# Projection with halves of heads as row tiles, both rotary tables in one VectorE product, and the values' bias added after attention

### What is the reference?

```python
def rope(Y):                       # Y: heads x tokens x 16
    theta = BASE ** (-2.0 * jnp.arange(d // 2) / d)
    C = pos[:, None] * concatenate([theta, theta])[None, :]
    Y2 = jnp.concatenate([-Y[..., d // 2:], Y[..., :d // 2]], axis=-1)
    return Y * cos(C) + Y2 * sin(C)

q, k, v = split_heads(x @ Wq.T + bq), split_heads(x @ Wk.T + bk), split_heads(x @ Wv.T + bv)
q, k = rope(q), rope(k)
att = softmax(where(tril, q @ k.T / sqrt(16), -inf))
y = merge_heads(att @ v) @ Wo.T + bo
x = layernorm(x + y)
x = layernorm(x + ffn(x))
```

### What was edited?

The rows of Wq and Wk are laid out so that one tile of 128 rows holds the first halves of all 16 heads and the next tile the second halves. A unit is now a pair of such tiles (16 pairs in place of 32 units). The rotation no longer needs a product on TensorE: VectorE multiplies both tiles by cosine and sine in one instruction of 128x2048, and a subtraction and an addition of 128x512 give the two halves. GpSimd's product is gone. The split works on pairs: two ScalarE copies and two VectorE subtractions of 128x1024. ScalarE moves the values out of PSUM without their bias; the bias is added after the division by the denominators, in `Prepare.scale`, by two more VectorE instructions for each chunk. The factor 1/4 of the queries moves into the scale of the exponential. SyncE stores the values of a unit ahead of the parts of an earlier one, the parts in 2 transfers of 384 KB for a pair, from 3 slots of pairs (before: 3 transfers of 128 KB for a unit, 4 slots of units). The early reads of `load_first` move from ScalarE's queue to SyncE's. TensorE begins `attend` when ScalarE has taken the last projected tile; it no longer waits there for VectorE's casts of `ident` and `mask`.

```diff
-    NU = UNITS * NCH
+    PAIRS = 2
+    NU = PAIRS * NCH
     BUFS = 3
-    SLOTS = 4
+    SLOTS = 3
 
     with ExitStack() as ctx:
...
+        bias = sb("bias", [P, 2 * PAIRS])
         xt = sb("xt", [P, BUFS, DH, CH])
-        cos = sb("cos", [P, BUFS, CH])
-        sin = sb("sin", [P, BUFS, CH])
-        lin = sb("lin", [P, 3, CH])
-        t1 = sb("t1", [P, 2, CH])
-        t2 = sb("t2", [P, 2, CH])
-        full = sb("full", [P, 2, CH])
-        rest = sb("rest", [P, 2, CH])
-        parts = sb("parts", [P, SLOTS, PARTS, CH], BF16)
+        table = sb("table", [P, BUFS, 2, CH])
+        lin = sb("lin", [P, 2, 2, CH])
+        turned = sb("turned", [P, 2, 2, CH])
+        full = sb("full", [P, 2, 2, CH])
+        rest = sb("rest", [P, 2, 2, CH])
+        parts = sb("parts", [P, SLOTS, PARTS, 2, CH], BF16)
         vals = sb("vals", [P, 2, 2, HEADS, VW])
-        main_ps = [ctx.enter_context(nc.psum_tensor(f"pr_main{i}", [P, CH], F32)) for i in range(3)]
-        rot_ps = [ctx.enter_context(nc.psum_tensor(f"pr_rot{i}", [P, CH], F32)) for i in range(2)]
+        main_ps = [ctx.enter_context(nc.psum_tensor(f"pr_main{i}", [P, CH], F32)) for i in range(4)]
         v_ps = [ctx.enter_context(nc.psum_tensor(f"pr_v{i}", [P, 2, D], F32)) for i in range(2)]
 
         w_loaded = [sem(f"w{a}_loaded") for a in "qkv"]
-        turn_loaded = sem("turn_loaded")
...
+        def load(queue, n):
+            u = n % BUFS
+            queue.dma_start(xt[:, u, :, :], io["xT"][n]).then_inc(x_loaded[u], 16)
+            queue.dma_start(table[:, u, :, :], io["table"][n]).then_inc(table_loaded[u], 16)
...
-                n, m = divmod(g, UNITS)
+                n, m = divmod(g, PAIRS)
                 if m == 0:
                     pe.wait_ge(x_loaded[n % BUFS], 16 * (n // BUFS + 1))
-                if n == 0 and m % DH == 0:
-                    pe.wait_ge(w_loaded[m // DH], 16)
-                if g >= 3:
-                    pe.wait_ge(lin_ready, g - 2)
-                cols = slice((m % DH) * P, (m % DH + 1) * P)
-                for c in range(DH):
-                    last = nc.tensor.matmul(main_ps[g % 3][:, :], w[m // DH][:, c, cols], xt[:, n % BUFS, c, :],
-                                            start=(c == 0), stop=(c == DH - 1))
-                last.then_inc(main_ready, 1)
-
-            def rotate(g):
-
-                if g == 0:
-                    pe.wait_ge(turn_loaded, 16)
-                if g >= 2:
-                    pe.wait_ge(t2_ready, g - 1)
-                pe.wait_ge(lin_ready, g + 1)
-                nc.tensor.matmul(rot_ps[g % 2][:, :], turn[:, :], lin[:, g % 3, :], start=True, stop=True).then_inc(rot_ready, 1)
+                if n == 0:
+                    pe.wait_ge(w_loaded[m], 16)
+                for half in range(2):
+                    if g >= 2:
+                        pe.wait_ge(lin_ready, 2 * (g - 2) + half + 1)
+                    bank = main_ps[2 * (g % 2) + half]
+                    for c in range(DH):
+                        last = nc.tensor.matmul(bank[:, :], w[m][:, c, half * P:(half + 1) * P], xt[:, n % BUFS, c, :],
+                                                start=(c == 0), stop=(c == DH - 1))
+                    last.then_inc(main_ready, 1)
...
-            main(0)
             for g in range(NU):
-                if g + 1 < NU:
-                    main(g + 1)
-                rotate(g)
-                if g % 2 == 1:
-                    values(g // UNITS, g % UNITS // 2)
+                main(g)
+                values(*divmod(g, PAIRS))
...
-            def load(n):
-                u = n % BUFS
-                act.dma_start(xt[:, u, :, :], io["xT"][n]).then_inc(x_loaded[u], 16)
-                act.dma_start(cos[:, u, :], io["cos"][n]).then_inc(cos_loaded[u], 16)
-                act.dma_start(sin[:, u, :], io["sin"][n]).then_inc(sin_loaded[u], 16)
-
             def linear(g):
 
-                m = g % UNITS
-                act.wait_ge(main_ready, g + 1)
-                if g >= 3:
-                    act.wait_ge(rot_ready, g - 2)
-                    act.wait_ge(t1_ready, g - 2)
-                nc.scalar.activation(lin[:, g % 3, :], main_ps[g % 3][:, :], ACT.Identity, bias=bias[:, m:m + 1],
-                                     scale=HD ** -0.5 if m < DH else 1.0).then_inc(lin_ready, 1)
+                m = g % PAIRS
+                for half in range(2):
+                    act.wait_ge(main_ready, 2 * g + half + 1)
+                    if g >= 2:
+                        act.wait_ge(turned_ready, g - 1)
+                    nc.scalar.activation(lin[:, g % 2, half, :], main_ps[2 * (g % 2) + half][:, :], ACT.Identity,
+                                         bias=bias[:, 2 * m + half:2 * m + half + 1]).then_inc(lin_ready, 1)
+
+            def take_values(n, i):
+
+                if n == 0:
+                    act.wait_ge(v_ones, 1)
+                else:
+                    act.wait_ge(v_stored[i], 32 * n)
+                act.wait_ge(v_ready, 2 * n + i + 1)
+                nc.scalar.activation(vals[:, i, :, :, 0:HD], v_ps[i][:, :, :].rearrange("p j (h d) -> p j h d", d=HD), ACT.Copy
+                                     ).then_inc(v_taken, 1)
 
             load_weight(act, 0, "WqT")
             act.dma_start(bias[:, :], io["bias"]).then_inc(bias_loaded, 16)
-            act.dma_start(cos[:, 0, :], io["cos"][0]).then_inc(cos_loaded[0], 16)
-            act.dma_start(sin[:, 0, :], io["sin"][0]).then_inc(sin_loaded[0], 16)
+            act.dma_start(table[:, 0, :, :], io["table"][0]).then_inc(table_loaded[0], 16)
             for n in range(1, BUFS):
-                load(n)
-            act.wait_ge(bias_ready, 1)
+                load(act, n)
+            act.wait_ge(bias_loaded, 16)
             linear(0)
             for g in range(NU + 1):
                 if g + 1 < NU:
                     linear(g + 1)
                 if g < NU:
-                    act.wait_ge(full_ready, g + 1)
+                    take_values(*divmod(g, PAIRS))
+                    act.wait_ge(full_ready, 2 * g + 2)
                     if g >= SLOTS:
-                        act.wait_ge(parts_stored[g % SLOTS], 16 * PARTS * (g // SLOTS))
-                    nc.scalar.activation(parts[:, g % SLOTS, 0, :], full[:, g % 2, :], ACT.Copy).then_inc(hi_ready, 1)
+                        act.wait_ge(parts_stored[g % SLOTS], 16 * 2 * (g // SLOTS))
+                    nc.scalar.activation(parts[:, g % SLOTS, 0, :, :], full[:, g % 2, :, :], ACT.Copy).then_inc(hi_ready, 1)
                 if g >= 1:
                     act.wait_ge(rest_ready, g)
-                    nc.scalar.activation(parts[:, (g - 1) % SLOTS, 1, :], rest[:, (g - 1) % 2, :], ACT.Copy
+                    nc.scalar.activation(parts[:, (g - 1) % SLOTS, 1, :, :], rest[:, (g - 1) % 2, :, :], ACT.Copy
                                          ).then_inc(mid_ready, 1)
-                n, m = divmod(g, UNITS)
+                n, m = divmod(g, PAIRS)
                 if m == 1 and 1 <= n and n - 1 + BUFS < NCH:
                     act.wait_ge(v_ready, 2 * n)
-                    act.wait_ge(t1_ready, UNITS * n)
-                    act.wait_ge(t2_ready, UNITS * n)
-                    load(n - 1 + BUFS)
-                if 2 <= n < 2 + FIRST_EARLY:
-                    if m == 0:
-                        for slot in range(SLOTS):
-                            act.wait_ge(parts_stored[slot], 16 * PARTS * (n - 1))
-                    front.load_first(act, qp_d, kp_d, n - 2, range(m, len(TERMS), UNITS))
+                    act.wait_ge(turned_ready, PAIRS * n)
+                    load(act, n - 1 + BUFS)
...
-            for g in range(NU):
-                n, m = divmod(g, UNITS)
-                if m == 0:
-                    pool.wait_ge(cos_loaded[n % BUFS], 16 * (n // BUFS + 1))
-                pool.wait_ge(lin_ready, g + 1)
-                if g >= 2:
-                    pool.wait_ge(full_ready, g - 1)
-                nc.gpsimd.tensor_tensor(t1[:, g % 2, :], lin[:, g % 3, :], cos[:, n % BUFS, :], ALU.mult
-                                        ).then_inc(t1_ready, 1)
...
-            dve.wait_ge(bias_loaded, 16)
-            nc.vector.tensor_scalar(bias[:, 0:DH], bias[:, 0:DH], HD ** -0.5, None, ALU.mult).then_inc(bias_ready, 1)
             for g in range(NU + 2):
-                n, m = divmod(g, UNITS)
+                n, m = divmod(g, PAIRS)
                 if g < NU:
                     if m == 0:
-                        dve.wait_ge(sin_loaded[n % BUFS], 16 * (n // BUFS + 1))
-                    dve.wait_ge(rot_ready, g + 1)
-                    nc.vector.tensor_tensor(t2[:, g % 2, :], rot_ps[g % 2][:, :], sin[:, n % BUFS, :], ALU.mult
-                                            ).then_inc(t2_ready, 1)
+                        dve.wait_ge(table_loaded[n % BUFS], 16 * (n // BUFS + 1))
+                    dve.wait_ge(lin_ready, 2 * g + 2)
+                    if g >= 1:
```

(158 more changed lines are left out.)

1 line of the change is left out of this document (removed).

### Where does the old version spend its time?

How to read it: one execution, slowest core, us unless ns; L and a number is a source line. 1 busy time by engine, 2 the same in 40 slices (tenths; PEclk the granted TensorE clock), 3 DMA queues, 4 the chain that set the end, 5 groups by cost and what they waited for, 6 DMA issues and landing times.

```text
span 2793.6 us, 39368 instructions
## 1 busy us (share of the span) xinstructions
PE 2729.1 (98%) x14880; PEld 1424.9 (51%) x14880; DVE 1899.9 (68%) x4003; ACT 1348.4 (48%) x2641; POOL 138.3 (5%) x206
## 2 busy tenths in 40 slices
PE   8899999999999999999999999999999999999998
PEld 4423333333333333333323333588888887888887
DVE  6999999888888888888887774633333352443343
ACT  4436666777776777777777776411111111000100
POOL 3300110001100001100000000000000000000000
PEclk9979999999999999999999999999999999999999
DMA  7731110001110011110001000411111132121100
GB/s 217 204 74 39 30 30 26 3 15 32 29 43 6 5 33 32 30 34 3 1 3 39 19 5 9 118 58 58 58 58 58 43 128 108 46 82 54 45 16 23
DMA packets 95613, 133.47 MB, mean 48 GB/s; under 512 B 31462, under 2 KB 69094, under 8 KB 91718
## 3 DMA queue, kind: packets, MB, share of 16 engines
q1 hardware_dynamic: 81452, 96.25, 10.7%
q0 software_dynamic: 6336, 23.34, 3.8%
q10 hardware_dynamic: 7648, 11.54, 1.5%
HBM read 83.77 MB, written 47.32 MB: 47 GB/s over the span
## 4 chain that ended last, share of the span: by engine, by line
PE 88%; DVE 6%; issue 2%; ACT 1%; DMA 1%; SPq 0%; ACTq 0%; POOLq 0%; POOL 0%; DVEq 0%
PE wi_f L984 19%; PE at_o L533 18%; PE at_row L498 17%; PE at_key L512 16%; PE na_h L1202 13%; PE na_y L1214 3%; DVE at_segmax L584 3%; DVE fr_masked L580 1%; DMA values<-pr_vals 1%; ACT at_probs L648 1%; PE at_key L515 1%; PE wi_p L833 1%; DVE pr_parts L252 0%; DVE pr_full L248 0%; PE pr_main L130 0%
## 5 line engine op out<-in xcount | busy, mean ns | idle before, releaser
L648 ACT ACTIVATE at_probs<-at_key 128x512 f32<-128x512 f32 (+3 forms) x2304 | 1127.3, 567 | 502.4 <-PE at_key L512 353.2
L584 DVE TENSOR_REDUCE at_segmax<-at_row 128x1 f32<-128x512 f32 x1792 | 1142.8, 684 | 169.2 <-PE at_row L498 164.9
L512 PE MATMUL at_key<-fr_q_stack,fr_k_stack 99*128 99x512 bf16 (+3 forms) x1152 | 415.0, 365 | 1.3 <-ACT at_probs L648 1.0
L498 PE MATMUL at_row<-fr_k_stack,fr_q_stack 96*128 96x512 bf16 (+3 forms) x1152 | 404.6, 376 | 10.8 <-DVE at_mask L612 5.5
L498 PE MATMUL at_row<-at_k_stack,at_q_stack 96*128 96x512 bf16 (+3 forms) x1152 | 408.1, 364 | 1.8 <-DVE at_segmax L584 1.1
L512 PE MATMUL at_key<-at_q_stack,at_k_stack 99*128 99x512 bf16 (+3 forms) x1152 | 402.2, 364 | 7.5 <-ACT at_probs L648 6.9
L1202 PE MATMUL na_h<-fr_h,fr_h2w_h 128*128 128x512 f32 x1024 | 322.1, 396 | 1.4 <-DVE fr_h L730 1.4
L533 PE MATMUL at_o<-at_probs,fr_values 128*32 128x512 f32 (+3 forms) x2304 | 289.0, 574 | 0.0
L533 PE MATMUL at_o<-at_probs,at_values 128*32 128x512 f32 (+3 forms) x2304 | 287.9, 572 | 0.0
L580 DVE CUSTOM_DVE_ANT_0 fr_masked<-at_row,fr_causal 128x384 f32<-128x384 f32 (+3 forms) x512 | 243.8, 483 | 45.1 <-PE at_row L498 44.7
L498 PEld LDWEIGHTS at_row<-fr_k_stack,fr_q_stack 96*128 96x128 bf16 x1152 | 110.3, 99 | 308.3 <-DVE at_segmax L584 160.1
(11 more groups left out here) (121 smaller groups left out, 2558.1 us busy)
## 6 DMA issues: line engine op xcount, KB each, us to landing
hidden<-wi_h SPq DMA_DIRECT2D x64, 256.0 KB, 2.0
na_h2f<-hidden SPq DMA_DIRECT2D x8, 1024.0 KB, 7.7
q_parts<-pr_parts SPq DMA_DIRECT2D x48, 128.0 KB, 2.4
k_parts<-pr_parts SPq DMA_DIRECT2D x48, 128.0 KB, 3.3
at_q_stack<-q_parts POOLq DMA_DIRECT2D x48, 128.0 KB, 3.5
at_k_stack<-k_parts POOLq DMA_DIRECT2D x48, 128.0 KB, 3.8
values<-pr_vals SPq DMA_DIRECT2D x32, 136.0 KB, 3.3
outputs<-at_outs SPq DMA_DIRECT2D x128, 34.0 KB
```

Source lines behind the costliest of these rows:

```text
L498: last = nc.tensor.matmul(bank[:, 0:w], qst[u][0:SROWS, c, h, i * P:(i + 1) * P], kst[u][0:SROWS, h, s * CH:s * CH + w], start=True, stop= ...
L512: last = nc.tensor.matmul(bank[:, q0:CH], kst[u][0:SROWS + PARTS, h, j * P:(j + 1) * P], qst[u][0:SROWS + PARTS, c, h, q0:CH], start=True, ...
L584: nc.vector.tensor_reduce(segmax[:, n % 2, h * TPC + i, s:s + 1], row_ps[r % RING_R][:, 0:w], op=ALU.max, axis=AX.X).then_inc(rows_taken, 1)
L648: nc.scalar.activation(probs[:, g % RING_P, h, q0:CH], key_ps[m % RING_K][:, q0:CH], ACT.Exp).then_inc(probs_ready, 1)
```

### How fast was the old version?

| | |
|---|---|
| time, median of 3 runs | 2791.91 us (2791.44 to 2791.95) |
| time of the profiled execution | 2795.36 us |
| its span in the trace | 2793.6 us |
| TensorE (PE) busy | 2729.1 us, 98% |
| VectorE (DVE) busy | 1899.9 us, 68% |
| ScalarE (ACT) busy | 1348.4 us, 48% |
| GpSimd (POOL) busy | 138.3 us, 5% |
| mean granted TensorE clock | 0.989 of full |

### What was expected?

VectorE was taken to bound the projection, with DMA holding it back: 18.5 us less work, some 5 us of waits given back, 2 or 3 lost to new waits, about 21 us off 2791.9, so 2771 us, range 2760 to 2783.

### Did it help?

About level: a run takes 0.39% less time than it did.

The changed kernel takes 2781.44 us (median of 6 runs, 2778.5 to 2784.34) against 2792.13 us of the kernel before (6 runs): a ratio of 0.9961, with a 95% interval of 0.995 to 0.9972. That is 10.7 us less. The profiled execution took 2782.96 us, its span is 2781.1 us.

A forecast was written before the change was run, and what follows sets the result against it.

The forecast's parts named there:

- VectorE ends the projection: Projection, until 133.7 us: VectorE is what ends it, and whatever it saves there moves everything behind it forward.
- The widths of the instructions: VectorE in the projection: 2.30 + 1.22 + 1.22 + 2 x 0.68 = 6.1 us a pair, sixteen pairs 98 us.
- The saving of 18.5 us: VectorE's work in the projection: 116.5 us before, 98 us after, so 18.5 us less.
- The wait for the rotation's product: VectorE in the projection: its 18.1 us wait for the rotation's matmul shrinks to the start, giving back some 5 us.
- GpSimd's product slowed VectorE: Projection: two VectorE groups read 912 and 949 ns instead of 682 because GpSimd works beside them; its product disappears.
- New small waits of 2 or 3 us: The changed kernel: new small waits may take 2 or 3 us of the gain.
- The rival named in the prediction: ScalarE waits for 768 KB stores from three slots; a pair takes 8.4 us, not 8; about 2799 us; chance of slower 0.04.
- The DMA as what holds it back: First 140 us: two main queues take some 102 us of all engines' time, nearly as long as a 112 us projection.
- The values' bias behind attention costs nothing: The late bias adds VectorE products in stages where TensorE is the limit, so nothing is counted.
- The wait of TensorE that the change drops: First score row: TensorE no longer waits for VectorE's mask cast, but with four score banks VectorE must still be free first.

### Why was the prediction right in direction and forecast twice the gain?

The prediction said 2771 us, with a range of 2760 to 2783, and measured were 2781.4 us, a ratio to the kernel before of 0.9961 (0.995 to 0.9972). The saving was 10.7 us where about 21 were forecast, and the time lies only 1.6 us inside the upper end of the range.

The main cause of the measured outcome: VectorE sets the end of the projection and has 14.2 us less to do there (92.2 us in place of 106.4, overlapping records counted once). But behind its start it meets 19.9 us of new waits, where the old ones that went were 14.1 us, since the bf16 parts of a pair, 768 KB, are stored from only three slots and land too late beside the other traffic. With a fourth slot and nothing else changed, these 19.9 us fell to 9.0, VectorE ended the projection at 112.8 us in place of 125.0, and the kernel took 2770.0 us, ratio 0.9917 (0.99 to 0.9933). Less traffic does it too, still on three slots: with the early reads of the stacks left out the projection ended at 110.6 us, in the trace of a single run.

Point by point:

- VectorE ends the projection, and what it saves there moves everything behind it: right. Its end moved by 8.3 us, the first product with the values by 8.8 us. Another 3.7 us in the profiled executions came during attention; no run isolates them.
- The widths of the instructions, 6.1 us a pair and 98 us in all: right. They measured 2288, 1222, 1219 and 2 x 685 ns, 96.3 us in all. The saving of 18.5 us read off them was too large: it compares sums of records, and back-to-back records overlap by about 0.07 us, in 160 instructions before and 80 after. With overlaps counted once it is 14.2 us.
- The wait for the rotation's product, 18.1 us, shrinks to the start and gives back some 5 us: the net is right by luck. Behind the start all 11.4 us of it went, and 6.4 us of new waits for TensorE came in the same place.
- GpSimd's product slowed VectorE: right. With 32 GpSimd products whose result nobody uses put beside the four-slot kernel, VectorE's busy time grew from 96.0 to 121.9 us and the kernel from 2770.0 to 2787.8 us. This is the price beside the new code, where twelve of the 16 first subtractions were hit and took about 2.05 us in place of 1.22; the kernel before was hit less often. For it an estimate from its means is (949 + 912 + 724 - 3 x 682) ns x 32 = 17.2 us, out of the 20.2 us by which VectorE's summed records fell. This suggests, though no run isolates it, that most of the change's worth is that GpSimd stands still. The Trainium skill says in "SBUF — State Buffer", section "Who interferes with whom", that a VectorE instruction with two SBUF inputs contends with a GpSimd instruction that reads SBUF. The traces agree: beside GpSimd a subtraction of two SBUF tiles went from a mean of 1218 to 1845 ns, and the next one, beside which GpSimd stood still, took 1212. In the kernel before eight such subtractions took about 1.75 us in place of 0.68, while the product with one input in PSUM stayed below 0.70 us even beside GpSimd.
- New small waits of 2 or 3 us: this step failed. They were 19.9 us: 13.5 before the first subtractions and 6.4 before the products. The new structure has larger transfers (384 KB, median 6.5 and 6.8 us to land; before 128 KB at 2.4 and 3.3 us), a shorter pace, and the values ahead of the parts in the same queue. ScalarE's copy that refills a slot waited 32.3 us in all for stores (5.3 before). Two things follow from one such wait: VectorE waits for the copy (13.4 us), and the load of x, which stands behind the copy in ScalarE's order, is issued late, so that TensorE waited 16.7 us for x, and VectorE in turn for TensorE (2.51 us before the product at 109.43 us). How much of the 6.4 us comes from this is not summed up.
- The rival named in the prediction, that ScalarE waits for the stores from three slots, had the right mechanism and the wrong size. It had a pair take 8.4 us in place of 8, and the kernel 2799 us. Products of successive pairs began (115.1 - 12.8) / 15 = 6.8 us apart, above the 6.1 us of the sum. By the same measure a pair took (128.3 - 12.6) / 15.5 = 7.5 us before, not 8.
- That the four-slot kernel meets the forecast of 2771 us is in part luck. Against the kernel before, its work fell by 14.8 us where 18.5 were forecast, and its waits behind the start by 5.1 us where 2 or 3 were.
- The DMA as what holds it back, since its two main queues take 102 us, nearly as long as the forecast projection of 112 us: half right. It did hold the projection back, but as landing time against slots and not as engine time. The engines' share in the stretch from 45 to 115 us was already 98% at 234 GB/s, and with a fourth slot the same stretch moved 270 GB/s at a share of 107%, so this share does not say how much time is left. With the values written in runs of 1088 bytes in place of 272, still on three slots, the projection ended at 115.0 us and the kernel took 2768.3 us (some 4 us of its gain fell behind its last computation and are not explained). The Trainium skill names in "DMA: Bandwidth & Descriptors", section "Why small descriptors are slow (HBM only)", a fixed overhead for each packet. The trace agrees as far as it goes: with a quarter of these packets, more was moved in less of the engines' time.
- The order of the stores, values first, does not help the projection: with the parts first, on three slots, it ended at 116.3 us in place of 125.0. The time was 2778.3 us, ratio 0.9946 (0.9929 to 0.9962), which overlaps the changed kernel's interval, so in the total this is not settled. The same holds for the early reads: with them put back on ScalarE's queue the projection ended at 118.9 us and the kernel took 2778.7 us.
- The values' bias behind attention costs nothing: right. From the last product with the values to the end the kernel took 1020.2 us before and after, with 14 of the 16 added VectorE instructions, of 482 ns each, in this stretch.
- The wait of TensorE that the change drops brings nothing, since VectorE must be free first: right. TensorE began score rows at 115.3 us, filled four banks and waited 9.9 us for VectorE.

### What carries over to other kernels?

When an engine on the path is relieved, size the ring behind it anew: compare the time from the end of a slot's work to the landing of its store (here 9.8 us in one turn, with a median of 6.5 and 6.8 us from issue) with the time until the slot is wanted again. A busy share of the DMA engines near 100% does not say that they are exhausted; one more slot, or fewer and longer runs, is a cheap test. When the mean of a group lies 40% above that of its twin of the same width, look at the single instructions and at what GpSimd does beside the slow ones, since taking that work away can be worth more than the instructions that one removes. And when forecasting from a sum of records, count the overlap of back-to-back ones once.

### What did the runs show of the hardware that was not expected?

- The granted clock of TensorE fell in the lighter projection. From 80 to 110 us it was 1.00 before and 0.77 after, between its two levels of 2.4 and 1.2 GHz, with TensorE busy 20.6 of 30 us. The group of products that followed a wait of 5.38 us for x took 5.72 us, and one that followed a wait of 5.82 us took 6.62 us, where the next ones took 3.60 us: such a wait of TensorE cost 2 to 3 us more than itself here.
- A GpSimd product of 128x512 in SBUF stretched VectorE's work by 25.9 us over 32 products, although no result of it was used. It took 1629 ns itself in the mean, and 1038 ns at the shortest.
- A single slot more let the same queues move 16% more bytes in the same 70 us (18.92 against 16.35 MB), where the share had already read 98%.
- VectorE instructions that follow each other without a gap have records that overlap by about 0.07 us here, so that the 160 of the projection before, 117.7 us in sum, occupied 106.4 us.
